# Two or more DMAs between a store and the next load of its slot, and an earlier end of the first variances

### Which function is being tuned?

```python
def _gn(v, G=32, eps=1e-5):
    B_, C_, H_, W_ = v.shape
    g = v.reshape(B_, G, C_ // G, H_, W_)
    m = jnp.mean(g, axis=(2, 3, 4), keepdims=True)
    s = jnp.var(g, axis=(2, 3, 4), keepdims=True)
    return ((g - m) / jnp.sqrt(s + eps)).reshape(v.shape)

# _displace(x, offset): h = w = 64, 16 channels for each of the 48 offsets
    off_px = offset * 64.0
    off_int = round(off_px)
    sub = off_px - off_int
    shifted = x moved by off_int, zero where it leaves the image
    kern = jnp.exp(-(kx * kx + ky * ky) / (2.0 * 0.5 * 0.5))
    kern = kern / kern.sum(axis=(1, 2), keepdims=True)
    out = depthwise 3x3 convolution of shifted with kern, padding 'SAME'

x = x + _displace(_gn(x), offset)
```

### What does the change do?

In the order of the DMAs, the pattern for the first six tiles stays. From tile 6 on, the loads are placed so that two or more other DMAs stand between the store from a slot and the load into it; before, load 6k+11 followed the store of tile 6k+1, from the same slot, with one load between, and load 6k+15 that of 6k+5 in the same way. All loads of the kernel stay in the order of their numbers. At the beginning, TensorE does five of the eight chunks of the first sum of unit 1, then the first variances, then the rest; tile 5 is summed by ScalarE with its accumulator (`sum_last`) and enters the sums by one narrow matmul (`last_sums`) in place of sixteen matmuls of 512 columns. ScalarE's order in unit 0 becomes variances, sum of tile 5, frame of tile 1, means of unit 1, first square, frame of tile 2, two more squares.

```diff
--- before.py
+++ after.py
@@ -80,7 +80,7 @@
 
         bands = sb("bands", [P, 2 * BIND, IMAGES])
         halves = sb("halves", [P, 2, BIND, IMAGES])
-        small = sb("small", [P, 53])
+        small = sb("small", [P, 54])
         zeros = small[:, 0:1]
         eps = small[:, 1:2]
         power = small[:, 2:5]
@@ -97,6 +97,8 @@
         own_sum = small[:, 48:49]
         mean_64 = small[:, 49:51]
         spread = small[:, 51:53]
+
+        last_sum = small[:, 53:54]
         col_w = col_flat.rearrange("p (u k) -> p u k", k=3)
         side_w = xs[:, SLOTS * PIX:SLOTS * PIX + 2 * TILES].rearrange("p (n k) -> p n k", k=2)
         base_w = sb("base_w", [P, POSITIONS, 3])
@@ -140,6 +142,7 @@
         vector_sum_ready = sem("vector_sum_ready")
         vector_own_ready = sem("vector_own_ready")
         own_ps_ready = sem("own_ps_ready")
+        last_sum_ready = sem("last_sum_ready")
         mean_64_ready = sem("mean_64_ready")
         spread_ready = sem("spread_ready")
         selectors_ready = sem("selectors_ready")
@@ -200,14 +203,20 @@
                 load(n)
 
 
-
-            AGAIN = [(), (0, 1), (), (2,), (3,), (4, 5)]
+            EARLY = [(), (0, 1), (), (2,), (3,), (4, 5)]
+            AGAIN = [(-1,), (0,), (1,), (), (2, 3), (4,)]
+            next_load = SLOTS
             for n in range(TILES):
                 store(n)
-                for i in AGAIN[n % len(AGAIN)]:
-                    m = n - n % len(AGAIN) + i + SLOTS
-                    if m < TILES:
-                        load(m)
+                for i in (EARLY if n < len(EARLY) else AGAIN)[n % len(EARLY)]:
+                    m = n - n % len(EARLY) + i + SLOTS
+
+                    if next_load <= m < TILES:
+                        for k in range(next_load, m + 1):
+                            load(k)
+                        next_load = m + 1
+            for k in range(next_load, TILES):
+                load(k)
             for s in range(SLOTS):
                 sp.wait_ge(stored[s], 16 * len(range(s, TILES, SLOTS)))
 
@@ -267,19 +276,24 @@
             SECOND, ALL, FIRST = by_band[:, 0:P], by_band[:, HALF:HALF + P], by_band[:, P:2 * P]
             OF_FIRST, SAME, OF_SECOND = by_half[:, 0:P], by_half[:, HALF:HALF + P], by_half[:, P:2 * P]
 
-            def sums(u, tiles):
+            def sums(u, tiles, chunks=range(CHUNKS)):
 
                 if u >= 2 and 0 in tiles:
                     pe.wait_ge(mean_sum_ready, u - 1)
                 for i in tiles:
                     n = u * UT + i
                     pe.wait_ge(loaded[n % SLOTS], 16 * (n // SLOTS + 1))
-                    for c in range(CHUNKS):
+                    for c in chunks:
                         last = nc.tensor.matmul(sum_ps[:, :], (FIRST, SAME, SECOND)[i],
                                                 slot_px(n, c * BANK, (c + 1) * BANK),
                                                 start=(i == 0 and c == 0), stop=(i == UT - 1 and c == CHUNKS - 1))
                     if i == UT - 1:
                         last.then_inc(sums_ready, 1)
+
+            def last_sums():
+
+                pe.wait_ge(last_sum_ready, 1)
+                nc.tensor.matmul(sum_ps[:, 0:1], SECOND, last_sum, start=False, stop=True).then_inc(sums_ready, 1)
 
             def means(u):
                 pe.wait_ge(mean_sum_ready, u)
@@ -342,9 +356,11 @@
 
                 if not u:
 
-                    sums(u + 1, range(1))
+                    sums(u + 1, range(1), range(5))
                     first_variances()
-                    sums(u + 1, range(1, UT))
+                    sums(u + 1, range(1), range(5, CHUNKS))
+                    sums(u + 1, range(1, UT - 1))
+                    last_sums()
                     means(u + 1)
                 elif u + 1 < UNITS:
 
@@ -432,6 +448,12 @@
                 act.wait_ge(fill_mean_ready, 1)
                 act.wait_ge(mean_64_ready, 1)
 
+            def sum_last():
+                n = 2 * UT - 1
+                act.wait_ge(loaded[n], 16)
+                act.wait_ge(squares_ready, UT)
+                nc.scalar.activation(unused[:, :], slot_px(n), ACT.Copy, accum_out=last_sum).then_inc(last_sum_ready, 1)
+
             def first_spread(i):
                 nc.scalar.activation(spread[:, i:i + 1], own_mean[:, i:i + 1], ACT.Square, scale=-64.0,
                                      bias=mean_64[:, i:i + 1]).then_inc(spread_ready, 1)
@@ -475,6 +497,19 @@
 
                     sum_means(u + 1)
                 variances(u, first)
+                if first:
+
+                    sum_last()
+                    fill_frame(u, 1)
+                    sum_means(u + 1)
+                    means(u + 1)
+                    act.wait_ge(last_sum_ready, 1)
+                    square(u + 1, 0)
+                    fill_frame(u, 2)
+                    means_to_fill(u + 1)
+                    square(u + 1, 1)
+                    square(u + 1, 2)
+                    return
                 if near_end:
 
                     fill_frame(u, 1)
```

### What does the profiler show before the change?

How to read it: one execution, slowest core, us unless ns; L and a number is a source line. 1 busy time by engine, 2 the same in 40 slices (tenths; PEclk the granted TensorE clock), 3 DMA queues, 4 the chain that set the end, 5 groups by cost and what they waited for, 6 DMA issues and landing times.

```text
span 1010.7 us, 9224 instructions
## 1 busy us (share of the span) xinstructions
PE 805.2 (80%) x2146; PEld 385.5 (38%) x2146; DVE 828.5 (82%) x550; ACT 661.5 (65%) x555; POOL 385.8 (38%) x348
## 2 busy tenths in 40 slices
PE   0999989878887888798987788789797898797910
PEld 0544444333433443344433334334343343343410
DVE  7459899989898997987979988894988959787695
ACT  7478787475767658767467756666667576564751
POOL 0304346351382533233056373542734126250432
PEclk9998998999899898988998899989899899999955
DMA  8996999999999999999999999999999999999967
GB/s 362 428 377 264 426 424 415 386 406 404 418 420 393 418 403 409 422 376 417 402 414 406 399 416 397 407 396 389 401 415 409 410 415 430 425 420 421 411 272 332
DMA packets 27822, 403.10 MB, mean 399 GB/s; under 512 B 3216, under 2 KB 3216, under 8 KB 3216
## 3 DMA queue, kind: packets, MB, share of 16 engines
q1 hardware_dynamic: 27792, 402.71, 97.2%
HBM read 201.38 MB, written 201.33 MB: 398 GB/s over the span
## 4 chain that ended last, share of the span: by engine, by line
DMA 58%; PE 15%; DVE 14%; POOL 5%; ACT 3%; issue 2%; SPq 1%; DVEq 1%; ACTq 1%; POOLq 0%
DMA out_dram<-xs 49%; PE sum_ps L278 13%; DMA xs<-x_dram 9%; DVE xs L666 3%; DVE xs L669 3%; DVE xs L672 3%; DVE smooth L662 2%; POOL small L242 2%; DVE smooth L657 2%; POOL small L246 1%; ACT frame L397 1%; POOL small L249 1%; ACT unused L456 1%; SPq L192 1%; POOL small L255 1%
## 5 line engine op out<-in xcount | busy, mean ns | idle before, releaser
L278 PE MATMUL sum_ps<-xs,bands 128*128 128x512 f32 x992 | 489.5, 651 | 41.6 <-DMA xs<-x_dram 41.6
L456 ACT ACTIVATE unused<-xs,small 128x4096 bf16 (+1 forms) x94 | 348.6, 3709 | 16.7 <-ACT small L446 7.1
L397 ACT ACTIVATE frame<-xs,small (+1 forms) x96 | 223.3, 2326 | 170.2 <-DVE smooth L662 167.5
L278 PEld LDWEIGHTS sum_ps<-xs,bands 128*128 128x128 f32 x992 | 201.6, 208 | 292.9 <-issue 251.0
L278 PE MATMUL sum_ps<-xs,halves 128*128 128x512 f32 x496 | 241.9, 644 | 56.1 <-DMA xs<-x_dram 56.1
L242 POOL TENSOR_TENSOR small<-small 128x3 f32<-128x3 f32 x32 | 53.1, 1660 | 587.8 <-ACT small L464 587.8
L657 DVE SCALAR_TENSOR_TENSOR smooth<-frame,xs 128x612 f32 (+5 forms) x96 | 163.6, 1704 | 81.5 <-ACT frame L407 67.1
L666 DVE SCALAR_TENSOR_TENSOR xs<-smooth,small,xs 128x612 f32 (+5 forms) x96 | 163.6, 1704 | 70.3 <-POOL small L255 68.1
L278 PEld LDWEIGHTS sum_ps<-xs,halves 128*128 128x128 f32 x496 | 100.2, 207 | 195.7 <-issue 119.8
L662 DVE SCALAR_TENSOR_TENSOR smooth<-frame,xs,smooth 128x612 f32<-128x612 f32 (+5 forms) x96 | 163.5, 1704 | 8.2 <-DVE smooth L657 5.0
L669 DVE SCALAR_TENSOR_TENSOR xs<-smooth,small,xs 128x594 f32 (+9 forms) x96 | 159.8, 1665 | 3.4
(11 more groups left out here) (128 smaller groups left out, 271.1 us busy)
## 6 DMA issues: line engine op xcount, KB each, us to landing
xs<-x_dram SPq DMA_DIRECT2D x96, 2048.0 KB, 11.1
out_dram<-xs SPq DMA_DIRECT2D x96, 2048.0 KB, 15.7
smooth<-offset_dram SPq DMA_DIRECT2D x1, 48.0 KB, 4.9
```

What stands on the lines that cost most here:

```text
L278: last = nc.tensor.matmul(sum_ps[:, :], (FIRST, SAME, SECOND)[i], slot_px(n, c * BANK, (c + 1) * BANK), start=(i == 0 and c == 0), stop=(i ...
L397: nc.scalar.activation(frame[:, bass.ds(b, rows * PITCH)].rearrange("p (r c) -> p r c", c=PITCH)[:, :, LEFT:LEFT + W], xs[:, bass.ds(a, ro ...
L456: nc.scalar.activation(unused[:, :], xs[:, bass.ds(n % SLOTS * PIX, PIX)], ACT.Square, bias=neg_mean[:, i:i + 1], accum_out=squares[:, i:i ...
```

### How fast was the old version?

| | |
|---|---|
| median of 3 executions | 1012.44 us |
| lowest and highest | 1002.70, 1017.20 us |
| the profiled execution, time | 1012.83 us |
| the profiled execution, span | 1010.7 us |
| TensorE, VectorE, ScalarE, GpSimd busy | 80%, 82%, 65%, 38% |
| moved by DMA | 403.10 MB, mean 399 GB/s |
| time of the DMA packets, share of 16 engines' span | 97.2% |

### Did it help?

Change in run time: -3.1%.

| | before | after |
|---|---|---|
| median | 1011.52 us (4 executions) | 979.71 us (4 executions) |
| lowest and highest | 1002.70, 1017.20 us | 976.85, 980.82 us |
| the profiled execution, span | 1010.7 us | 974.9 us |
| TensorE, VectorE, ScalarE busy | 80%, 82%, 65% | 81%, 85%, 68% |
| moved by DMA, mean | 403.10 MB, 399 GB/s | 403.10 MB, 413 GB/s |

The ratio is 0.9689, with a 95% interval of 0.9615 to 0.9763: about 32 us less. The same bytes are moved, and VectorE and ScalarE are busy for as long as before, within 1%. TensorE has 20 us less (805.2 to 785.3): sixteen matmuls of 512 columns are gone, about 7 us, and the mean of the 496 matmuls with the weights `halves` fell from 644 to 614 ns, 14 us. The granted clock does not explain the second part, as its mean was lower after (0.888 against 0.897); why it fell stays open.

What follows compares the result with a forecast made beforehand. The prediction took the kernel to be bound by its transfers. From 1012.4 us it took 6 us for the beginning and 4 us for the middle, giving about 1002 us, range 984 to 1013 us.

Steps and rivals of the forecast that it cites:

- The middle is bound by transfers, so only a higher rate helps.: From 125 to 960 us: DMA share 1.00 at 404 to 415 GB/s, so no engine's work shortens that stretch.
- A share of 1.00 leaves no gap to close, so the new order gives some 4 us.: Middle, 835 us: little expected; a rate higher by half a per cent would give about 4 us.
- the case that the share hides stalls between transfers: Large gain: rate from 408 to 420 GB/s, 24 us, about 982 us; faster by over 2% had chance 0.25.
- The beginning gives 6 us.: Start: second and third stores some 9 us earlier, closing most of the hole; 6 us of its 8.5 us counted.
- the variances: Start: the first variances reach ScalarE about 2.5 us sooner, with TensorE's chunks before them cut from eight to five.
- the sums of unit 1: Start: they end 8 us sooner, with a tile taken from TensorE and the 2.5 us partly kept.
- VectorE's start on tile 2: Start: the frame of tile 2, for which VectorE waited 11.80 us, comes about 8 us sooner or more.
- The hole at 75 to 100 us: Start: DMA share 0.66 there, 8.5 us without transfers, most of it to be closed by earlier stores.
- Nothing is lost by loads that go out later.: Middle: loads shifted behind a later store are not those the next units' variances wait for; no loss expected.
- The end stays.: End of the kernel, where transfers thin out: no change expected.

### Why the prediction missed the size

The kernel became 32 us faster, 979.7 us, ratio 0.969 (0.962 to 0.976). About 1002 us were forecast, in a range of 984 to 1013 us, so the time lies below the range.

The main cause of the outcome is the order of the DMAs: with the new order alone, and the old beginning, the kernel took 987.2 us where the old one took 1010.9, 23.6 us less. Before, four loads in every six tiles were issued when a single other transfer was under way, and they took 5.64 us each of the queue's time in the trace, on average, instead of 4.86 us. The loss does not need the engines' work: SyncE's DMAs alone, one execution each, took 988.4 us in the old order and 946.8 us in the new one. The second cause is the new beginning, which alone took 999.4 us, 11.5 us less.

Point by point:

- *The middle is bound by transfers, so only a higher rate helps.* Right. The rate rose from 408 to 420 GB/s (125 to 400 us) and from 404 to 423 GB/s (400 to 700 us).
- *A share of 1.00 leaves no gap to close, so the new order gives some 4 us.* This is the step that failed. By the issue times in the two traces the middle gave 24.8 us, and 23.6 us as the order measured alone. The share counts the time of packets on the way; a slow packet fills it as well as a fast one. With the DMAs alone it read 99.4% at 408 GB/s and 99.9% at 426 GB/s, and the time in packets fell by 37 of the 41.7 us by which the span fell. Between the two full kernels it fell by 25 of 35.8 us. The page before had the sign of it: the slices of the middle stood between 376 and 430 GB/s, all at a share of 0.9 or more, and 430 was the better measure of what the queue can do. The prediction saw that a single transfer was under way at some waits, and named 420 GB/s and 982 us for the case that the share hides stalls between transfers. That case came true in its size, 24.8 us where it gave 24, though as slow packets more than as stalls; the prediction gave it too little weight, and its 982 us lay outside its own range.
- *The beginning gives 6 us.* The mechanism was right: the variances came 3.0 us sooner (about 2.5 forecast), the sums of unit 1 8.9 us sooner (8 forecast), VectorE's start on tile 2 12.7 us. The size was too small: the seventh store went out 10.8 us sooner, and the beginning alone measured 11.5 us. By 125 us the kernel before had moved 25 us x (361 + 428 + 390 + 247 + 428) GB/s = 46.4 MB and the changed one 25 us x (367 + 428 + 403 + 423 + 398) GB/s = 50.5 MB; the difference of 4.1 MB is 10 us at 408 GB/s. The hole at 75 to 100 us was closed wholly, where 6 us of it were counted; by the rate it was (408 - 247) / 408 of 25 us, 9.9 us, and not the 8.5 us that the share gave; and the window before it had a small lack as well, 390 against 403 GB/s.
- *Nothing is lost by loads that go out later.* Right. TensorE's matmuls of the sums waited 97.7 us for loads before (130 to 950 us), and 55.5 us after (130 to 925 us).
- *The end stays.* Right, 0.2 us.

What kept the kernel from the whole 41.6 us that the order is worth without engines: after the change, SyncE waits 314 us in the middle for VectorE to finish tiles (40 us before), DMA's part of the chain of waits fell from 58% to 22%, and VectorE and TensorE have 28% and 24% of it. A part of the gain has turned into a wait for the engines, and 10 us are still lost in the changed kernel's loads behind two transfers, 5.07 us each where they took 4.89 us with the DMAs alone and 4.86 us is undisturbed. That the engines' waits alone make the difference of some 18 us is argued from the traces; no run took the engines' waits away one by one.

What stays open is why packets are slow behind a single transfer, and why the price of such a load varies. With the DMAs alone it was 5.64 us where four of six loads were so placed, and 5.30 us where all six were. A load right behind another load paid more than one right behind a store, 5.98 against 5.30 us and 5.59 against 5.01 us; as half of the loads were of either kind in both runs, that does not explain the difference between them.

### What carries over to other kernels?

A DMA share near 100% does not say that the engines move all they can: here it stood at 1.00 at 404 GB/s and at 423 GB/s. Where the rate changes from slice to slice, compare the slices with the best of them, and take the difference as what the order of the DMAs may be worth at most. On a queue on which a load waits for the store from its own buffer, place the load so that two or more other transfers stand between, as far as the compute that needs it allows. To price the order of the DMAs, run them alone: it takes one small kernel, and it tells the transfers' part from that of the engines.

### What did the runs show of the hardware?

- A load of 2 MB took 4.8 to 5.1 us of the queue's time on average when two or more transfers were under way at its issue, 5.30 to 5.64 us with one, and 8.64 us with none, 3.8 us more than the 4.86 us of an undisturbed transfer. With DMAs alone and two or more between, the rate was 430 to 431 GB/s in the middle; with nothing between it was 308 to 311 GB/s.
- The Trainium skill, page "DMA: Bandwidth & Descriptors", section "Specifications", gives a fabric ceiling of 435 GB/s; the traces agree, with 433 GB/s in the fastest of the 40 slices of any run.
- The Trainium skill, same page, section "Anatomy of one DMA — SWDGE (gpsimd) path", puts a fixed cost of about 2.0 us on each DMA, most of it the receipt of the last byte before the semaphore moves, beside bytes / 436e9; for 2.097 MB the estimate by it is 6.8 us for a transfer by itself. That fit is for DMAs that GpSimd issues; for these, which SyncE issues, the run with nothing between has 8.64 us for a load, and the measurement decides.
- One transfer of 4.86 us in front was not enough to hide what a load loses by itself, as the 5.30 to 5.64 us of the loads behind one transfer show.
- By the issues and landings in the trace of the kernel before, every one of the 16 DMA engines had a part that had not landed, at all times from 130 to 900 us; a part that had not landed need not have been moving, so this doesn't tell whether an engine had nothing to move for a moment. In the middle the busy share was 0.83 to 0.84 with nothing between, where the queue ran empty at each load, and 0.99 to 1.01 in all other runs.
- A 16 KB packet took 611 ns in the median in every run. What changed was the share of slow ones, over 650 ns: with the DMAs alone, from 130 to 880 us, 0.2% with two or more between, 8.4% in the old order, 8.3% with one between throughout, and 20.7% with nothing between.
